# The expert-bias matmul of a graph network's mixture stage, from float32 to three bfloat16 parts

## The chip, the cores and the metric

The kernel runs on one core of a Trainium2 chip. The metric is the device time of one execution in microseconds (us). The kernel before took 3033.62 us, the median of 3 runs (3031.24 to 3037.5).

## What is computed

Two graph layers and two mixture-of-experts layers follow one another over 6250 nodes of 256 features. The change touches the first mixture layer only. Each node picks one of 32 experts, goes through that expert's two small matrices and gets that expert's two biases:

```python
idx = jnp.argmax(logits, axis=-1)
h = jax.nn.relu(jnp.einsum('nd,ndh->nh', xf, take(W1, idx)) + take(b1, idx))
out = jnp.einsum('nh,nhd->nd', h, take(W2, idx)) + take(b2, idx)      # 32 experts, b2 is 32 x 256
out = jax.nn.relu(out)
```

Before it stands a graph attention layer (each node gathers a row of 268 numbers for each of its incoming edges); behind it come the products of every node with 16 relation matrices, which the next graph layer gathers from.

## The kernel before, in words

The nodes are sorted by their number of edges and cut into 49 tiles of 128. The function `attention` does attention, the first mixture layer and the relation products in one stage, as a pipeline over pairs of tiles; there are 24 pairs and a last single tile. Each engine has its own program, and semaphores tie them:

- **GpSimd (POOL)** issues the gathers of edge rows, one indirect DMA for each edge column (L812), after two small ones for each tile (L788, L818). It may write the middle columns of a tile only when VectorE has summed the tile before (it waits on `summed`).
- **VectorE (DVE)** works on a tile: scores (L1181 to L1186), the weighted sum (L1212 to L1232), the new node row (L1274 to L1285). In the first tile of pair i it also finishes pair i-3 of the mixture layer (`finish`, L1138, which waits on `made`) and chooses the experts of pair i-2 (`choose`, L1118 to L1128, which waits on `routed`). `choose` writes `hot`, a one-hot row of 128 for each node.
- **ScalarE (ACT)** computes the exponentials of the scores (L855), the two copies of the turned one-hot matrix (`nots`, L885, and `ones`, L886), the relus (L896), and it copies out the relation products (L905). All of these stand in one fixed order, so an exponential comes after copies that wait for TensorE.
- **TensorE (PE)** takes for pair g, in this order: relation products of pair g-2 (L1056), the turn of `hot` (L1002), the first matrices of all experts with a mask from `nots` (L1021, L1015), the second matrices (L1039), the bias b2 as a product of `ones` and `b2` (L1044), more relation products, and the router of pair g+1 (L992).

The matmuls of float32 operands appear in the trace as two records each; those of bfloat16 operands (L1015, L1002) as one. `b2` is a 128 x 256 float32 tile whose first 32 rows hold the biases and whose other rows are zero, and `ones` is the one-hot matrix in float32, so the product picks a row for each node. It closes the accumulation of the pair's output, one matmul for each tile (49 in all).

The early pairs are written out by hand: in pair 1, behind its first tile (tile 2), VectorE waits for the weights (`w_in`) and calls `choose(0)`.

Of the kernel before, what the change touches and what calls it, by code (L numbers as in the profile page):

```python
# [16 lines left out]
F32 = mybir.dt.float32  # L17
BF16 = mybir.dt.bfloat16
I32 = mybir.dt.int32
U32 = mybir.dt.uint32  # L20
ALU = mybir.AluOpType
# [3 lines left out]
P = 128  # L25
N_NODES, N_EDGES, D = 6250, 100000, 256
# [32 lines left out]
E0, H0 = 32, 64  # L59
# [37 lines left out]
def spread(ap, axis, shape):  # L97

    return ap.unsqueeze(axis).broadcast_to(shape)
# [496 lines left out]
def attention(p: Program):  # L596
# [6 lines left out]
    nc, a = p.nc, p.a  # L603
# [3 lines left out]
    BANKS = BLOCKS // 2  # L607
    PT = 2 * P
    BIG = 2.0 ** 100
    HALF = BLOCKS // 2  # L610
    CHUNKS_T = RELS // 2
    CW = 2 * D
# [2 lines left out]
    with p.phase() as ctx:  # L615
        def sb(n, s, d):
            return ctx.enter_context(nc.sbuf_tensor(n, s, d))
# [26 lines left out]
        w2 = sb("mo_w2", [P, BLOCKS, D], F32)  # L644
        b1 = sb("mo_b1", [P, BLOCKS], F32)
        b2 = sb("mo_b2", [P, D], F32)
        rwt = sb("mo_rwt", [P, KD, E0], F32)
        rb = sb("mo_rb", [P, E0], F32)
        other = sb("mo_other", [P, E0, H0], BF16)
# [10 lines left out]
        expert = sb("mo_expert", [P, 2], F32)  # L660
        hot = sb("mo_hot", [P, 2, P], BF16)
        nots = sb("mo_nots", [P, PT], BF16)
        ones = sb("mo_ones", [P, PT], F32)
        ht = sb("mo_ht", [P, HALF, PT], F32)
        wr = sb("tr_wr", [P, KD, RELS * D], F32)
        xn2 = sb("tr_xn", [P, 2, D], F32)
# [11 lines left out]
            p.sem(f"gat_t_{x}") for x in ("at", "window", "idx", "rows", "scores", "p", "done", "steps", "begin"))  # L678
        w_in, set_in, set_turned, set_ready, other_ready, b2_cleared = (
            p.sem(f"mo_{x}") for x in ("w_in", "set_in", "set_turned", "set_ready", "other_ready", "b2_cleared"))  # L680
        W_LOADS = 5
        varied, rooted, warmed, normed, x_turned, copied, routed, chosen, one_turned, hot_ready, hidden, relued, made, taken = (
            p.sem(f"mo_{x}") for x in ("varied", "rooted", "warmed", "normed", "x_turned", "copied", "routed", "chosen",
                                       "one_turned", "hot_ready", "hidden", "relued", "made", "taken"))
# [49 lines left out]
        @block.sync  # L734
        def _(sp):
            flat = a["L0_gnn_bias"]
            sp.dma_start(bias[:], bass.AP(tensor=flat.tensor, offset=0, ap=[[0, P], [1, D]])).then_inc(bias_in, 16)
            sp.dma_start(rw[:], a["L0_ffn_router_w"]).then_inc(set_in, 16)
            sp.dma_start(b1_rows[:], a["L0_ffn_b1"].rearrange("(b e) h -> b (e h)", e=P // H0)).then_inc(set_in, 16)
            sp.dma_start(rb[:], bass.AP(tensor=a["L0_ffn_router_b"].tensor, offset=0, ap=[[0, P], [1, E0]])).then_inc(w_in, 16)  # L740
            sp.wait_ge(b2_cleared, 1)
            sp.dma_start(b2[0:E0, :], a["L0_ffn_b2"]).then_inc(w_in, 16)
            for k in range(KD):
                sp.dma_start(w1[:, k, :].rearrange("q (e h) -> q e h", h=H0),
                             a["L0_ffn_W1"][:, k * P:(k + 1) * P, :].rearrange("e q h -> q e h")).then_inc(w_in, 16)
            sp.dma_start(w2[:], a["L0_ffn_W2"].rearrange("e h d -> (e h) d").rearrange("(b f) d -> f b d", f=P)).then_inc(w_in, 16)
            sp.sem_inc(x_stored, 16 * RING)
            sp.wait_ge(x_taken, 4)
            for k in range(KD):
                sp.dma_start(wr[:, k, :].rearrange("q (r o) -> q r o", o=D),  # L750
                             a["L1_gnn_weight"][:, k * P:(k + 1) * P, :].rearrange("r q o -> q r o")).then_inc(wr_in, 16)
            sp.wait_ge(w_in, 16 * W_LOADS)
            sp.wait_ge(set_in, 32)
            sp.wait_ge(bias_in, 16)
            sp.wait_ge(wr_in, 16 * KD)
            moved = p.x_moved.rearrange("(t q) d -> q t d", q=P)
            table = p.transformed.rearrange("(t q r) d -> t q (r d)", q=P, r=RELS)

            def store(g):
                n = width(g)  # L760
                if n:
                    sp.wait_ge(taken, g + 1)
                    sp.wait_ge(x_stored, 16 * (g + RING))
                    p.alone(sp)
                    sp.dma_start(moved[:, bass.ds(2 * g, n), :], xr[:, bass.ds(slot(g) * 2, n), :]).then_inc(x_stored, 16)

            def store_chunks(g):
                for c in range(CHUNKS_T * width(g)):
                    sp.wait_ge(evacuated, g * 2 * CHUNKS_T + c + 1)
                    p.alone(sp)  # L770
                    sp.dma_start(table[bass.ds(2 * g + c // CHUNKS_T, 1), :, c % CHUNKS_T * CW:(c % CHUNKS_T + 1) * CW]
                                 .rearrange("o q c -> (o q) c"), trow[c % SLOTS_T][:]).then_inc(stored[c % SLOTS_T], 16)

            def pair(i):
                store(i - 3)
                store_chunks(i - 4)

            in_pairs(sp, pair, 5)
            for i in range(PAIRS, PAIRS + 5):
                pair(i)  # L780
            sp.wait_ge(x_stored, 16 * (PAIRS + 1 + RING))
            for s in range(SLOTS_T):
                sp.wait_ge(stored[s], 16 * NT * CHUNKS_T // SLOTS_T)
# [63 lines left out]
        def _(act):  # L847
# [40 lines left out]
            def relus(g, k):  # L888
                n = width(g)
                if n:  # L890
# [3 lines left out]
                    for h in range(2):  # L894
                        b = 2 * k + h
                        ins = act.activation(ht[:, b % HALF, 0:n * P], p.bank[2 + k % 2][:, h * PT:h * PT + n * P], ACT.Relu,  # L896
                                             bias=b1[:, b:b + 1])
# [62 lines left out]
        def _(pe):  # L960
# [70 lines left out]
            def outof(g, k):  # L1031
                n = width(g)
                if n:
                    if k == 0:
                        at_least(pe, taken, g)
                    pe.wait_ge(relued, g * BANKS + k + 1)
                    for u in range(n):
                        for b in range(2 * k, 2 * k + 2):
                            ins = pe.matmul(p.bank[4 + u][:, 0:D], ht[:, b % HALF, u * P:(u + 1) * P], w2[:, b, :],  # L1039
                                            start=(b == 0), stop=False)  # L1040
                    ins.then_inc(spent, 1)
                    if k == BANKS - 1:
                        for u in range(n):
                            ins = pe.matmul(p.bank[4 + u][:, 0:D], ones[:, u * P:(u + 1) * P], b2[:], start=False, stop=True)  # L1044
                        ins.then_inc(made, 1)

            def chunk(g, c):
# [35 lines left out]
            route(0)  # L1083
            pe.wait_ge(w_in, 16 * W_LOADS)
            in_pairs(pe, pair, 3, PAIRS - 1)
# [3 lines left out]
        @block.vector  # L1089
        def _(dve):  # L1090
            chain = Chain(p, dve, setup)
            dve.memset(b2[:], 0.0).then_inc(b2_cleared, 1)
            dve.memset(rows[:, WIDTH // 2:WIDTH - COLS1[0], :], 0.0).then_inc(cleared, 1)
            for u in range(2):
# [3 lines left out]
            chain(dve.memset(score[:], LOWEST))  # L1098
            chain(dve.tensor_copy(identb[:], p.ident[:]))
            dve.tensor_scalar(other[:], spread(p.ident[:, 0:E0], 2, [P, E0, H0]), BIG, None, ALU.mult).then_inc(other_ready, 1)  # L1100

            dve.wait_ge(cleared, 2)
            dve.wait_ge(placed, 1)
            dve.wait_ge(bias_in, 16)
            chain, chain_k = Chain(p, dve, step), Chain(p, dve, t_steps)
# [6 lines left out]
            def choose(g):  # L1112
                n = width(g)
                if not n:
                    return
                dve.wait_ge(routed, 1)
                dve.sem_inc(routed, -1)
                chain_c(dve.tensor_tensor(logits[:, 0:n, :], p.bank[1][:, 0:n * E0].rearrange("q (u e) -> q u e", e=E0),  # L1118
                                          spread(rb[:], 1, [P, n, E0]), ALU.add))
                for u in range(n):  # L1120
                    ins = dve.max(best[:, u, :], logits[:, u, :])
                chain_c(ins)
                for u in range(n):
                    ins = dve.max_index(best_i[:, u, :], best[:, u, :], logits[:, u, :])
                chain_c(ins)
                chain_c(dve.tensor_copy(expert[:, 0:n], best_i[:, 0:n, 0]))
                chain_c.back(CHOOSE_STEPS)
                dve.tensor_tensor(hot[:, 0:n, :], spread(expert[:, 0:n], 2, [P, n, P]),  # L1128
                                  spread(p.count[:], 1, [P, n, P]), ALU.is_equal).then_inc(chosen, 1)

            def finish(g):
                n = width(g)
# [39 lines left out]
            def tile(i, u, t):  # L1172
# [112 lines left out]
                chain(dve.bn_aggr(mom[:, u, 0:2], stats[:, u, :]))  # L1285
                chain.back(LAST_STEPS if i is PAIRS else STEPS)

            def pair(i):
                if isinstance(i, int) and i in (1, 2):
                    lagged(i)  # L1290
                    if i == 1:
                        dve.wait_ge(set_turned, 1)
                    norms(i)
                for u in range(2):
                    tile(i, u, 2 * i + u)
                    if isinstance(i, int) and i == 1 and u == 0:
                        dve.wait_ge(w_in, 16 * W_LOADS)
                        choose(0)

            in_pairs(dve, pair, LAG)  # L1300
# [841 lines left out]
```

## Time and profile before

| | us |
|---|---|
| median of 3 runs | 3033.62 |
| the profiled execution's own time | 3030.64 |
| its span | 3028.8 |
| TensorE busy | 2529.5 (84%) |
| GpSimd busy | 1947.3 (64%) |
| VectorE busy | 1785.2 (59%) |
| ScalarE busy | 906.6 (30%) |

The span is what the trace covers; the 1.84 us beside it lie outside. Busy shares are averages over stages of different kinds, so they don't say what a change in one stage is worth; for that the stage's own rows are read.

### The profile page before, as it was taken

The page shows a single profiled execution, that of the slowest core. Times are in us where ns is not written, and L with a number is a line of the kernel's source. Part 1 is how long each engine was busy: PE and PEld are TensorE (multiplying, and loading weights), DVE is VectorE, ACT ScalarE, POOL GpSimd, SP SyncE. Part 2 cuts the span into 40 slices and gives each one's busy share as a digit, 9 for nine tenths or more (in the row PEclk, how much of TensorE's full clock was granted, in tenths as well). Part 3 has the DMA queues.
Part 4 walks back from the last instruction along what each step waited for, and adds up shares of the span by engine and source line. Part 5 has one row for each costly group of instructions (what it writes and reads, how often), then busy time and mean ns, then how long its engine had stood idle before and what let it go on. Part 6 is the DMA issues. An engine that isn't in the chain of part 4 may idle for free. (4 is left out here: it accounts for less than half of the span.)

```text
span 3028.8 us, 39157 instructions
## 1 busy us (share of the span) xinstructions
PE 2529.5 (84%) x9508; PEld 1701.3 (56%) x9508; DVE 1785.2 (59%) x4152; ACT 906.6 (30%) x1799; POOL 1947.3 (64%) x1892
## 2 busy tenths in 40 slices
PE   4626999999999999998869953999999999940497
PEld 3515666666666666665546622666666666630265
DVE  6867665656566766666652016665556555444688
ACT  2312343334333433333223321333333333300321
POOL 6377746665667777787750027777777777776255
PEclk9858999999999999999989976999999999965699
DMA  7463545455545555555541265555556455443332
GB/s 247 115 191 93 149 143 150 137 157 151 152 141 165 163 157 156 164 171 153 153 123 70 82 218 183 152 156 156 150 155 184 143 147 150 142 121 99 123 123 69
DMA packets 257283, 443.01 MB, mean 146 GB/s; under 512 B 51178, under 2 KB 148066, under 8 KB 257186
## 3 DMA queue, kind: packets, MB, share of 16 engines
q0 software_dynamic: 84608, 232.41, 28.9%
q1 hardware_dynamic: 136626, 176.53, 16.9%
q10 hardware_dynamic: 35952, 33.04, 3.3%
q8 instruction: 29, 0.48, 0.1%
q14 instruction: 68, 0.56, 0.1%
HBM read 275.36 MB, written 166.45 MB: 146 GB/s over the span
## 5 line engine op out<-in xcount | busy, mean ns | idle before, releaser
L812 POOL DMA_INDIRECT gat_rows<-h_table,idx x799 | 902.9, 1130 | 374.9 <-issue 235.7
L1444 POOL DMA_INDIRECT rel_rows<-transformed,rel_idx x799 | 755.3, 945 | 468.0 <-issue 460.8
L1056 PE MATMUL bank<-tr_wr,tr_xt 128*128 128x512 f32 x1568 | 722.9, 601 | 51.1 <-ACT tr_row L905 46.2
L1056 PEld LDWEIGHTS bank<-tr_wr,tr_xt 128*128 128x128 f32 x1568 | 297.0, 192 | 334.0 <-issue 270.5
L905 ACT ACTIVATE tr_row<-bank 128x512 f32<-128x512 f32 x392 | 233.6, 597 | 661.5 <-PE bank L1056 636.2
L1499 PE MATMUL bank<-ex_xt,ex_w 128*128 128x512 f32 x896 | 420.2, 596 | 8.6 <-ACT ex_ht L1575 7.1
L1640 DVE SCALAR_TENSOR_TENSOR bank<-rel_rows,rel_now,bank 128x256 f32<-128x256 f32 x823 | 403.2, 490 | 40.3
L1021 PE MATMUL bank<-mo_xt,mo_w 128*128 128x256 f32 (+1 forms) x1600 | 408.9, 379 | 19.4 <-ACT mo_ht L896 17.7
L1508 PE MATMUL bank<-ex_w,ex_ht 128*128 128x256 f32 x1792 | 420.7, 380 | 0.0
L1508 PEld LDWEIGHTS bank<-ex_w,ex_ht 128*128 128x128 f32 x1792 | 341.6, 191 | 129.1 <-issue 93.6
L1039 PE MATMUL bank<-mo_w,mo_ht 128*128 128x256 f32 x1568 | 368.9, 381 | 5.3 <-ACT mo_ht L896 5.3
L1021 PEld LDWEIGHTS bank<-mo_xt,mo_w 128*128 128x128 f32 x1600 | 287.0, 193 | 111.3 <-issue 57.9
L1039 PEld LDWEIGHTS bank<-mo_w,mo_ht 128*128 128x128 f32 x1568 | 299.6, 191 | 55.5 <-issue 11.0
L1212 DVE TENSOR_TENSOR gat_rows<-gat_rows 128x1024 f32<-128x1024 f32 (+1 forms) x169 | 254.7, 1531 | 111.4 <-DVEq L1203 111.2
L1499 PEld LDWEIGHTS bank<-ex_xt,ex_w 128*128 128x128 f32 x896 | 171.1, 191 | 142.2 <-issue 121.3
L1575 ACT ACTIVATE ex_ht<-bank,ex_b 128x512 f32<-128x512 f32 x224 | 153.2, 686 | 275.6 <-ACTq L1574 275.6
L896 ACT ACTIVATE mo_ht<-bank,mo_b 128x256 f32<-128x256 f32 (+1 forms) x400 | 164.9, 464 | 229.2 <-PE bank L1021 198.2
L1217 DVE TENSOR_TENSOR gat_rows<-gat_rows 128x1056 f32<-128x1056 f32 x169 | 212.0, 1255 | 1.7
L1583 ACT ACTIVATE ex_y<-bank 128x256 f32<-128x256 f32 x224 | 85.8, 383 | 232.2 <-ACTq L1582 232.2
L1649 DVE CAST rel_idx<-win 128x32 int32 (+1 forms) x49 | 12.1, 246 | 216.2 <-DMA rel_rows<-transformed,rel_idx 213.2
L1532 PE MATMUL bank<-ms,rec 128*128 128x1 f32 x84 | 14.8, 308 | 137.3 <-DVEq L1723 97.9
L1181 DVE TENSOR_TENSOR gat_score<-gat_rows,gat_x 128x256 f32<-128x256 f32 x49 | 30.6, 625 | 140.7 <-DMA gat_rows<-h_table,idx 122.1
(296 smaller groups left out, 2252.4 us busy)
## 6 DMA issues: line engine op xcount, KB each, us to landing
transformed<-tr_row SPq DMA_DIRECT2D x392, 256.0 KB, 2.3
ys<-ex_y ACTq DMA_DIRECT2D x224, 128.0 KB, 2.0
gat_rows<-h_table,idx POOLq DMA_INDIRECT x799
rel_rows<-transformed,rel_idx POOLq DMA_INDIRECT x799
ex_w<-L_ffn_W SPq DMA_DIRECT2D x16, 512.0 KB, 12.1
ff_ye<-ys SPq DMA_DIRECT2D x14, 512.0 KB, 7.4
h_table<-hrow SPq DMA_DIRECT2D x49, 132.0 KB, 2.6
records<-xa SPq DMA_DIRECT2D x49, 132.0 KB
```

The costliest lines, as they stand in the source:

```text
L812: pool.indirect_dma_start(out=rows[:, column(u, j), :], out_offset=None, in_=p.h_table[:], in_offset=bass.IndirectOffsetOnAxis(ap=idx[u][: ...
L896: ins = act.activation(ht[:, b % HALF, 0:n * P], p.bank[2 + k % 2][:, h * PT:h * PT + n * P], ACT.Relu, bias=b1[:, b:b + 1])
L905: act.activation(trow[c % SLOTS_T][:], p.bank[6 + c % 2][:], ACT.Copy).then_inc(evacuated, 1)
L1021: ins = pe.matmul(to[h], w1[:, kd, b * P:(b + 1) * P], xt[:, kd, 0:n * P], start=(h == 0 and kd == 0), stop=(h == 1 and kd == KD - 1))
L1039: ins = pe.matmul(p.bank[4 + u][:, 0:D], ht[:, b % HALF, u * P:(u + 1) * P], w2[:, b, :], start=(b == 0), stop=False)
L1056: ins = pe.matmul(p.bank[6 + c % 2][:], xt2[:, k, u * P:(u + 1) * P], wr[:, k, m * CW:(m + 1) * CW], start=(k == 0), stop=(k == KD - 1))
L1212: dve.tensor_tensor(m[:, :, :, 0:HEAD_DIM], m[:, :, :, 0:HEAD_DIM], m[:, :, :, HEAD_DIM:HW].broadcast_to([P, COLS[s], HEADS, HEAD_DIM]), A ...
L1217: dve.tensor_tensor(total, total, columns(u, JCOL, 2 * JCOL) if s == 0 else part(s), ALU.add).then_inc(summing, 1)
L1444: pool.indirect_dma_start(out=rows[:, column(u, j), :], out_offset=None, in_=p.transformed[:], in_offset=bass.IndirectOffsetOnAxis(ap=idx[ ...
L1499: ins = pe.matmul(p.bank[3 + n % 2][:], w1[:, e, k, f * P:(f + 1) * P], xt[:, k, :], start=(k == 0), stop=(k == KD - 1))
L1508: ins = pe.matmul(p.bank[5 + m % 3][:, 0:D], ht[:, e % 2 * F + f, j * P:(j + 1) * P], w2[:, e * F + f, :], start=(f == 0), stop=(f == F - 1))
L1640: return dve.scalar_tensor_tensor(total, row, w, total, ALU.mult, ALU.add)
```

## The change

The bias product is made of bfloat16 operands. So that no digit is lost, `b2` is split into three bfloat16 tiles whose sum is the float32 value (the value rounded, the remainder rounded, the remainder of that); they stand below one another in one 128 x 256 tile, `b2_parts`, in rows 0 to 31, 32 to 63 and 64 to 95. The one-hot row of a node then needs three ones, which `choose` gets by comparing with `expert_of` (0 to 31, three times, and -1) where it compared with the count 0 to 127. One bfloat16 matmul thus adds all three parts. The mask from `nots` multiplies rows that are zero beyond 32, so the further ones do not reach it.

The parts are computed on VectorE (`split_b2`), behind the wait for the weights and ahead of `choose(0)`. b2 is loaded three times, by three DMAs on their own semaphore.

```diff
+            dve.memset(b2_parts[:], 0.0)
             dve.memset(b2[:], 0.0).then_inc(b2_cleared, 1)
...
+            chain(dve.memset(expert_of[:], -1.0))
+            for part in range(PARTS_B):
+                ins = dve.tensor_copy(expert_of[:, part * E0:(part + 1) * E0], p.count[:, 0:E0])
+            chain(ins)
...
-        ones = sb("mo_ones", [P, PT], F32)
+        ones = sb("mo_ones", [P, PT], BF16)
...
-            sp.dma_start(b2[0:E0, :], a["L0_ffn_b2"]).then_inc(w_in, 16)
+            for part in range(PARTS_B):
+                sp.dma_start(b2[part * E0:(part + 1) * E0, :], a["L0_ffn_b2"]).then_inc(b2_in, 16)
...
+                        if isinstance(g, int) and g == 0:
+                            pe.wait_ge(b2_ready, 1)
                         for u in range(n):
-                            ins = pe.matmul(p.bank[4 + u][:, 0:D], ones[:, u * P:(u + 1) * P], b2[:], start=False, stop=True)
+                            ins = pe.matmul(p.bank[4 + u][:, 0:D], ones[:, u * P:(u + 1) * P], b2_parts[:], start=False, stop=True)
...
                 dve.tensor_tensor(hot[:, 0:n, :], spread(expert[:, 0:n], 2, [P, n, P]),
-                                  spread(p.count[:], 1, [P, n, P]), ALU.is_equal).then_inc(chosen, 1)
+                                  spread(expert_of[:], 1, [P, n, P]), ALU.is_equal).then_inc(chosen, 1)
...
+            def split_b2():
+                split = Chain(p, dve, b2_split)
+                dve.wait_ge(b2_in, 16 * PARTS_B)
+                for part in range(PARTS_B):
+                    split(dve.tensor_copy(b2_part[:], b2[:]))
+                    split(dve.tensor_copy(b2_parts[part * E0:(part + 1) * E0, :], b2_part[part * E0:(part + 1) * E0, :]))
+                    if part < PARTS_B - 1:
+                        split(dve.tensor_tensor(b2[:], b2[:], b2_part[:], ALU.subtract))
+                dve.sem_inc(b2_ready, 1)
...
                         dve.wait_ge(w_in, 16 * W_LOADS)
+                        split_b2()
                         choose(0)
```

A `split(...)` step waits for its own end before the next one starts.

On VectorE, behind tile 2 (mo_b stands for the tile `b2`), the program before had:

```order
L1285 BN_AGGR mo_mom<-mo_stats 128x2
L1118 TENSOR_TENSOR mo_logits<-bank,mo_rb 128x64
L1121 MAX mo_best<-mo_logits 128x8 x2
L1124 MAX_INDEX mo_best_i<-mo_best,mo_logits 128x8 x2
L1126 CAST mo_expert<-mo_best_i 128x2
L1128 TENSOR_TENSOR mo_hot<-mo_expert,count 128x256
```

At the same place now (`b2_part` is mo_b_part, `b2_parts` is mo_b_parts):

```order
L1298 BN_AGGR mo_mom<-mo_stats 128x2
L1305 CAST mo_b_part<-mo_b 128x256
L1306 COPY mo_b_parts<-mo_b_part 32x256
L1308 TENSOR_TENSOR mo_b<-mo_b,mo_b_part 128x256
L1305 CAST mo_b_part<-mo_b 128x256
L1306 COPY mo_b_parts<-mo_b_part 32x256
L1308 TENSOR_TENSOR mo_b<-mo_b,mo_b_part 128x256
L1305 CAST mo_b_part<-mo_b 128x256
L1306 COPY mo_b_parts<-mo_b_part 32x256
L1131 TENSOR_TENSOR mo_logits<-bank,mo_rb 128x64
L1134 MAX mo_best<-mo_logits 128x8 x2
```

Eight instructions stand between tile 2 and the choice for pair 0. They run once.

On TensorE, at the end of pair 0, before:

```order
L1039 MATMUL bank<-mo_w,mo_ht 128x256 x12
L1044 MATMUL bank<-mo_b,mo_ones 128x256 x2
L992 MATMUL bank<-mo_rwt,mo_xt 128x32 x4
L1002 MATMUL bank<-mo_identb,mo_hot 128x128 x2
```

and now:

```order
L1045 MATMUL bank<-mo_w,mo_ht 128x256 x12
L1052 MATMUL bank<-mo_b_parts,mo_ones 128x256 x2
L998 MATMUL bank<-mo_rwt,mo_xt 128x32 x4
L1008 MATMUL bank<-mo_identb,mo_hot 128x128 x2
```

Nothing moves there; the bias product has other operands.

## Rows read from the trace of the kernel before

**Rows 1.** Busy time by stage; each pair of numbers is busy us and instructions.

```profile
core 0: us, PE busy (x) PEld busy (x) DVE busy (x) ACT busy (x) POOL busy (x), PEclk, DMA share, GB/s
...
142.70:285.00 142.30, 45.44 (x199) 37.01 (x199) 95.93 (x198) 28.12 (x47) 110.76 (x98) 0.67 0.53 149
285.00:1286.00 1001.00, 998.47 (x3848) 671.89 (x3848) 634.41 (x1276) 360.81 (x695) 679.64 (x608) 1.00 0.52 151
1286.00:1577.00 291.00, 243.26 (x913) 160.28 (x912) 175.55 (x309) 83.82 (x166) 227.10 (x194) 0.94 0.52 150
1577.00:1788.00 211.00, 201.44 (x719) 123.33 (x719) 35.08 (x82) 76.24 (x148) 0.00 (x0) 0.98 0.25 94
```

**Rows 2.** Timeline of TensorE: start, length over all, instruction, [idle before <- releaser].

```profile
909.94 1.03 PE L1044 MATMUL bank<-mo_b,mo_ones 128*128 128x256 f32 x4
...
961.93 0.38 PE L1015 MATMUL bank<-mo_nots,mo_other 128*128 128x256 bf16 x2
962.15 1.03 PE L1021 MATMUL bank<-mo_xt,mo_w 128*128 128x256 f32 x4
...
969.91 1.03 PE L1044 MATMUL bank<-mo_b,mo_ones 128*128 128x256 f32 x4
970.78 3.60 PE L1056 MATMUL bank<-tr_wr,tr_xt 128*128 128x512 f32 x8
```

**Rows 3.** Timeline of POOL, its waits in the stretch 930 to 1060.

```profile
934.49 0.94 POOL L812 DMA_INDIRECT gat_rows<-h_table,idx  x1 [5.14 <-DVEq L1233]
...
994.35 0.94 POOL L812 DMA_INDIRECT gat_rows<-h_table,idx  x1 [1.54 <-DVEq L1233]
996.90 0.94 POOL L788 DMA_INDIRECT w_buf<-pairs,w_at  x1 [1.61 <-issue]
...
1054.64 0.94 POOL L812 DMA_INDIRECT gat_rows<-h_table,idx  x1 [0.36 <-issue]
...
1057.70 0.94 POOL L788 DMA_INDIRECT w_buf<-pairs,w_at  x1 [0.87 <-issue]
```

**Rows 4.** Timeline of VectorE, the choice in two pairs.

```profile
915.80 0.23 DVE L1118 TENSOR_TENSOR mo_logits<-bank,mo_rb 128x64 f32<-128x64 f32 x1 [2.49 <-DVEq L1117]
...
975.77 0.23 DVE L1118 TENSOR_TENSOR mo_logits<-bank,mo_rb 128x64 f32<-128x64 f32 x1 [1.42 <-DVEq L1117]
```

**Rows 5.** Timeline, VectorE and TensorE, at the last gather and behind it.

```profile
1573.79 0.62 DVE L1181 TENSOR_TENSOR gat_score<-gat_rows,gat_x 128x256 f32<-128x256 f32 x1 [23.86 <-DMA gat_rows<-h_table,idx]
...
1577.81 6.67 PE L1056 MATMUL bank<-tr_wr,tr_xt 128*128 128x512 f32 x8 [23.97 <-ACT tr_row L905]
...
1629.23 0.76 DVE L1138 SCALAR_TENSOR_TENSOR tr_x<-bank,tr_x 128x256 f32<-128x256 f32 x2 [24.77 <-PE bank L1044]
```

**Rows 6.** Timeline, VectorE and TensorE, in the first pairs.

```profile
211.61 0.23 DVE L1118 TENSOR_TENSOR mo_logits<-bank,mo_rb 128x64 f32<-128x64 f32 x1 [0.29 <-DVEq L1117]
...
249.55 0.24 DVE L1176 TENSOR_SCALAR gat_mask<-gat_place,info 128x32 f32<-128x32 f32 x1 [1.79 <-issue]
252.20 0.62 DVE L1181 TENSOR_TENSOR gat_score<-gat_rows,gat_x 128x256 f32<-128x256 f32 x1 [2.41 <-DMA gat_rows<-h_table,idx]
...
261.65 0.23 DVE L1118 TENSOR_TENSOR mo_logits<-bank,mo_rb 128x64 f32<-128x64 f32 x1 [5.45 <-DVEq L1117]
...
285.40 2.07 PE L1021 MATMUL bank<-mo_xt,mo_w 128*128 128x256 f32 x4 [16.56 <-ACT mo_ht L896]
```

**Rows 7.** Timeline, POOL and VectorE, gathers issued beside VectorE work.

```profile
147.72 1.80 POOL L812 DMA_INDIRECT gat_rows<-h_table,idx  x1 [0.30 <-issue]
147.91 0.23 DVE L1099 CAST mo_identb<-ident 128x128 bf16<-128x128 f32 x1
148.17 1.23 DVE L1100 TENSOR_SCALAR mo_other<-ident 128x2048 bf16<-128x2048 f32 x1
...
179.10 0.42 DVE L1184 TENSOR_TENSOR gat_score<-gat_score,gat_mask 128x256 f32<-128x256 f32 x1
...
203.82 1.25 DVE L1217 TENSOR_TENSOR gat_rows<-gat_rows 128x1056 f32<-128x1056 f32 x1
203.89 2.00 POOL L812 DMA_INDIRECT gat_rows<-h_table,idx  x1 [0.30 <-issue]
```

More of the change, by code:

```diff
@@ L609, in attention @@
     BIG = 2.0 ** 100
+    PARTS_B = 3
     HALF = BLOCKS // 2
@@ L646, in attention @@
         b2 = sb("mo_b2", [P, D], F32)
+        b2_part = sb("mo_b2_part", [P, D], BF16)
+        b2_parts = sb("mo_b2_parts", [P, D], BF16)
+        expert_of = sb("mo_expert_of", [P, P], F32)
         rwt = sb("mo_rwt", [P, KD, E0], F32)
@@ L680, in attention @@
             p.sem(f"mo_{x}") for x in ("w_in", "set_in", "set_turned", "set_ready", "other_ready", "b2_cleared"))
-        W_LOADS = 5
+        W_LOADS = 4
+        b2_in, b2_ready, b2_split = (p.sem(f"mo_{x}") for x in ("b2_in", "b2_ready", "b2_split"))
         varied, rooted, warmed, normed, x_turned, copied, routed, chosen, one_turned, hot_ready, hidden, relued, made, taken = (
```

## The prediction

> **What bounds the kernel now.** The page says TensorE 84% busy over the whole span. The bias product lives only in the attention stage, from about 143 to 1788 us, so I read busy time by stage first [rows 1]. From 285 to 1286 TensorE is busy 998.47 of 1001 us: it is the bound. From 1286 to 1577 it is busy 243.26 of 291 us: something else sets the pace. From 1577 to 1788 GpSimd does nothing and TensorE is busy 201.44 of 211 us: TensorE again.
>
> Then the waits, to see who hands the pace to whom. GpSimd issues all gathers and can run ahead of nobody, so its own gaps tell where it is held. An unheld gather starts 0.30 us behind the last one [rows 7]. In the pair around 934 it waits 5.14 us for VectorE's sum, around 994 1.54 us, and around 1054 only 0.36 [rows 3]; the pattern 0.36 and 0.87 stands once more 60 us later, and after that I find no gap over 0.31 us up to the last gather. VectorE in turn waits for TensorE's router in these pairs: 2.49 us before the choice at 915.80, 1.42 at 975.77 [rows 4], and then no longer. So TensorE paces everyone up to about 994 to 1114; from there the gathers run at GpSimd's own speed until the last one lands at 1573.79, where VectorE has waited 23.86 us and TensorE restarts at 1577.81 after 23.97 us idle [rows 5]. Behind that VectorE waits 24.77 us for the bias product of pair 22 itself [rows 5].
>
> The pieces of this chain say which of the 49 bias products count: those before GpSimd comes loose, and those after 1577. What TensorE saves between is swallowed by the 23.97 us of idle time.
>
> **What one bias product saves.** A pair's two products are 4 records, from 969.91 to the next instruction's start at 970.78, 0.87 us, or 0.216 a record [rows 2]; their shown length of 1.03 includes a tail that the next overlaps. Two bfloat16 matmuls of the same 128x256 shape take from 961.93 to 962.15, 0.22 us, and the float32 ones behind them start at once [rows 2]. So 0.87 - 0.22 = 0.65 us a pair, 0.32 for the last single tile. If everything counted, 24 x 0.65 + 0.32 = 15.9 us.
>
> **Pairs 1 to 12.** TensorE's bias products stand 59.97 us apart (909.94 and 969.91 [rows 2]); counting back, the one at 969.91 is pair 12's, and from the restart at 285.40 [rows 6], in pair 1, TensorE runs without an idle gap. The wait of 1.42 us at 975.77 is released behind that product. Its floor, as in the pairs after, is about 0.3 us, so 1.1 us is real, which one pair's 0.65 does not use up: GpSimd at 994.35 comes earlier by all of 12 x 0.65 = 7.8 us.
>
> **Pairs 13 and 14.** At 1054.64 GpSimd was held by little: 0.36 - 0.30 and, at 1057.70, 0.87 - 0.30 [rows 3], together 0.63 us, and as much a pair later. TensorE would bring the release 0.65 earlier each time, but GpSimd gains only what it was held. That is between 0 (if 0.57 of it is work, not wait) and 1.26 us; the gap of 0.87 comes just behind a held gather, as 1.61 does behind 1.54 [rows 3], so I take it as part of the holding: 1.2 us.
>
> **Pairs 15 to 21.** Nothing: GpSimd's gathers hide it. If that cover were gone it would be 7 x 0.65 = 4.5 us more.
>
> **Pairs 22, 23 and the last tile.** TensorE is the chain: 0.65 + 0.65 + 0.32 = 1.6 us.
>
> **The split, and pair 0.** Eight instructions, each waited for, are added before the choice at 211.61 [rows 6]. The two subtractions have a like in the 128x256 two-input operation, 0.42 us [rows 7]. The three casts have none of their size: 0.23 is the nearest, for half of it, and 0.42 the other end. The three copies of 32x256 lie between 0.12 (an estimate, half of the 0.23, for they move bfloat16 only) and 0.42. With 0.04 between steps that is 0.84 + 0.69 + 0.36 + 0.3 = 2.2 us at least and 3.7 at most; I take 2.7, nearer the small ones since these are bfloat16 results. VectorE comes to its next tile but one at 249.55 + 2.7 = 252.25 and then needs another 0.4 for the mask; before, it sat 2.41 us there until the gather landed, and started at 252.20 [rows 6]. So most of the delay is covered by the gather and 0.1 to 1.5 us are left, I take 0.5. That instruction leads through the exponential to TensorE's last matmuls of pair 0. Against it stands pair 0's own saving, 0.65, for VectorE waits 5.45 us for what stands right behind that product at 261.65 [rows 6]. TensorE's restart at 285.40 hangs on VectorE from there. Net -0.65 + 0.5, call it -0.1, within -0.6 and +0.9. The wait that is added on TensorE (once, pair 0) is for a value that is ready before the first matmul of pair 0, because it stands ahead of the choice that this matmul needs; behind it would queue the router of pair 1, but it costs nothing. Loading b2 three times, the two memsets and the three copies for `expert_of` fall before the first tile's rows have landed, for which VectorE waits anyway. ScalarE's copy into `ones` writes less and I count it the same, as its sibling into `nots` is already bfloat16. The choice compares the same number of elements.
>
> **What the extra VectorE work does to GpSimd.** A gather's issue takes 0.95 us alone and 1.80 beside the cast of 0.23 and the conversion of 1.23 us [rows 7]. By that row the new casts and copies can slow one or two gathers, together by less than their own length, say 0.3 to 1 us; it acts in parallel with VectorE's delay on the same landing at 252.20, so it is inside the 0.1 to 1.5.
>
> A gather also takes 2.00 us beside a two-input operation of 1.25 us [rows 7]. The Trainium skill (SBUF — State Buffer, Who interferes with whom) says that copies and casts in a 2-port mode block the making of descriptors, and that `tensor_tensor` has no such mode and did not stall it. By that rule the two subtractions would be free for GpSimd and only the six copies count. The trace disagrees on the second half; the rule would take at most the subtractions' part off, and leave the sum where it is.
>
> **Sum.** 7.8 + 1.2 + 0 + 1.6 + 0.1 = 10.7 us off the profiled execution's 3030.64, so 3019.9. The median of the runs shown is 2.98 us higher; from it, 3033.62 - 10.7 = 3022.9, which I give as 3023.0. For the likeliest case by itself, with pairs 13 and 14 at 0 to 1.26 and the start at -0.6 to +0.9, the gain is 8.5 to 11.3, so 3022 to 3025, and with the runs' own spread 3019 to 3027.
>
> **The rivals.**
> *All of it counts* (3033.6 - 15.9 = 3017.7). It would need GpSimd's gathers to be held by TensorE all the way, for instance through ScalarE, whose exponentials stand behind TensorE's results. Against it: the 23.97 us of TensorE idle time [rows 5]. Chance 0.08.
> *The delay of the start passes through.* If the landing at 252.20 is itself late because GpSimd was slowed by the split and by the copies before tile 0, the 3.7 us and another 1 us are paid in full where the sum has 0.5: gain 10.7 - 4.2 = 6.5, less the uncertain 1.2 = 5.3, so 3027 to 3028. For it: GpSimd is busy 110.76 us of the 142.30 in that stretch [rows 1], and the rest is the 0.30 between its gathers. Against it: the instructions are short. Chance 0.13.
> *The pace was never the matmul time.* The pair's 59.97 us could be set by ScalarE copying out relation products, or by their stores; then 0.65 us turn into idle time each pair. For it: the copies and TensorE alternate on two banks. Against it: 998.47 busy of 1001 [rows 1], no gap. 3033 us, chance 0.09.
> *Slower.* GpSimd sets 1117 to 1571. How many of its gathers fall beside VectorE's long operations and take 2.00 instead of 0.95 us [rows 7] depends on how the two engines stand to each other, and with TensorE 10 us earlier VectorE's mixture work falls elsewhere in a tile. One more slow gather in each of the 13 tiles of that stretch costs 13 x 1.05 = 13.7 us, which outweighs 10.7: 3033.6 + 3.0 = 3036.6. It decides from 11 such gathers on. Against it: the long operations follow the tile's landing, so that they fall on the same gathers. Chance 0.08.
> The forecast has 0.62.
>
> **How the numbers follow.** What a measurement of this kernel can tell from no change is about 0.2%, 6 us. Faster by more: the forecast 0.60 of its 0.62, the first rival 0.08, half of the second 0.06, in all 0.74. Within: the rest of those, 0.02 + 0.07, and the third with 0.08, 0.17. Slower: 0.09, which is the fourth and a little of the third. The range from 3017 to 3031.5 takes in the forecast, the first two rivals and the way to the third, and leaves out no more than 2 in 10.
>
> **What would show it.** The bias product (98 records before) has 49 records about 0.11 us apart. TensorE's bias products of pairs 2 to 12 stand 59.3 us apart. GpSimd's waits near 994 fall to about 0.9 and at 1054 vanish. The last gather lands about 9 us earlier, TensorE's idle time there is longer by some 5 us, and the stage ends 10 to 11 us earlier. The restart of TensorE at 285.40 moves by less than 1 us. The prediction is wrong if the pairs keep 59.97 us, if the last landing moves by less than 6 us, or if the stretch from GpSimd's last hold to the last landing is longer than before.

## The result and the profile after

The changed kernel takes 3027.68 us, the median of 8 runs (3024.86 to 3031.23), against 3035.31 us (3031.24 to 3037.5) for the kernel before in the same measurement: a ratio of 0.9972, with a 95% interval of 0.9963 to 0.9981. By this ratio the change takes 8.5 us off (5.8 to 11.2), where 10.7 were forecast; the two medians lie 7.6 us apart. In absolute terms 3023.0 us were forecast from a kernel before of 3033.62 us, and the kernel before stood 1.7 us higher in this measurement. The profiled execution took 3028.91 us with a span of 3027.1; one execution is up to 4 us off its median either way, so the spans of two single ones say little about the change, and the stage is read instead.

The same windows, cut where the new trace has the same events (last pair without a gap, last gather, end of the stage) [rows 1]:

```profile
core 0: us, PE busy (x) PEld busy (x) DVE busy (x) ACT busy (x) POOL busy (x), PEclk, DMA share, GB/s
...
285.00:1217.00 932.00, 928.11 (x3587) 619.93 (x3585) 592.67 (x1198) 338.21 (x650) 636.90 (x567) 1.00 0.52 152
1217.00:1574.00 357.00, 304.31 (x1130) 198.45 (x1130) 213.22 (x386) 105.87 (x209) 279.65 (x237) 0.93 0.52 149
1574.00:1783.00 209.00, 199.29 (x714) 121.30 (x714) 35.07 (x82) 76.43 (x148) 0.00 (x0) 0.98 0.25 95
```

TensorE's gapless stretch ends 69 us earlier, one pair and the saving of the others; the stretch paced by the gathers is that much longer.

TensorE's timeline [rows 2]:

```profile
903.60 0.38 PE L1052 MATMUL bank<-mo_b_parts,mo_ones 128*128 128x256 bf16 x2
903.82 1.02 PE L1064 MATMUL bank<-tr_wr,tr_xt 128*128 128x512 f32 x2
...
962.93 0.38 PE L1052 MATMUL bank<-mo_b_parts,mo_ones 128*128 128x256 bf16 x2
```

Two records, 0.22 us to the next instruction, and pairs 59.33 us apart where they were 59.97. Pair 12's product starts 6.98 us earlier.

GpSimd's waits, and VectorE's before the choice of the same pair [rows 3, 4]:

```profile
927.27 0.95 POOL L818 DMA_INDIRECT gat_rows<-h_table,idx  x1 [2.83 <-DVEq L1246]
...
987.11 0.95 POOL L818 DMA_INDIRECT gat_rows<-h_table,idx  x1 [0.36 <-issue]
989.66 0.95 POOL L794 DMA_INDIRECT w_buf<-pairs,w_at  x1 [1.60 <-issue]
```

```profile
968.15 0.23 DVE L1131 TENSOR_TENSOR mo_logits<-bank,mo_rb 128x64 f32<-128x64 f32 x1 [0.65 <-DVEq L1130]
```

GpSimd comes loose at 987 to 990, 7.2 us earlier; the holds near 1054 and 1114 are gone. The wait near 994 is down from 1.54 to 0.36, where the forecast said 0.9. VectorE's wait has shrunk from 1.42 to 0.65. Neither size can be leaned on: in a second trace of each kernel (below) GpSimd's wait at this place is 1.54 before and 2.84 after, and VectorE's 1.61 and 2.04. It is the moment at which GpSimd comes loose that repeats, within 0.8 us.

The end of the gathers and what follows [rows 5]:

```profile
1570.60 0.62 DVE L1194 TENSOR_TENSOR gat_score<-gat_rows,gat_x 128x256 f32<-128x256 f32 x1 [24.25 <-DMA gat_rows<-h_table,idx]
...
1574.63 6.12 PE L1064 MATMUL bank<-tr_wr,tr_xt 128*128 128x512 f32 x8 [24.93 <-ACT tr_row L911]
...
1624.85 0.75 DVE L1151 SCALAR_TENSOR_TENSOR tr_x<-bank,tr_x 128x256 f32<-128x256 f32 x2 [23.59 <-PE bank L1052]
```

The last gather lands only 3.19 us earlier. Of 7.2 us at the start of the free stretch (from there to the last landing nothing holds GpSimd for long) 4 are lost in it. The forecast had such a loss only as a rival. The stage ends at 1783.48 against 1788.81 (first matmul of the next), 5.3 us earlier. TensorE's last idle gap is 24.93 us long, only 1.0 longer, where some 5 were forecast; its idle time from 285 us to the restart is up by 6.3 us (50.3 to 56.6, from the windows), and the rest of it lies in smaller gaps ahead of the last one.

The first pairs, with the split [rows 6]:

```profile
211.82 0.29 DVE L1305 CAST mo_b_part<-mo_b 128x256 bf16<-128x256 f32 x1 [0.22 <-DVEq L93]
212.15 0.35 DVE L1306 COPY mo_b_parts<-mo_b_part 32x256 bf16<-32x256 bf16 x1
212.53 0.43 DVE L1308 TENSOR_TENSOR mo_b<-mo_b,mo_b_part 128x256 f32<-128x256 f32 x1
...
214.83 0.23 DVE L1131 TENSOR_TENSOR mo_logits<-bank,mo_rb 128x64 f32<-128x64 f32 x1 [0.26 <-DVEq L1130]
...
252.98 0.62 DVE L1194 TENSOR_TENSOR gat_score<-gat_rows,gat_x 128x256 f32<-128x256 f32 x1 [0.32 <-DMA gat_rows<-h_table,idx]
```

The choice comes 3.22 us later (0.27 of it was there before the split), and in this pair of traces the delay is covered but for 0.78: VectorE's wait of 2.41 us for the gather has become 0.32.

### The profile page after: what moved, and what is told of

It reads as the page before. It is cut to its first block and busy times, and to the rows that moved or that the text cites. A ratio compares the mean times of both kernels' runs of the same rounds, so it can differ in the third digit from the quotient of the medians.

```text
span 3027.1 us, 39077 instructions
## 1 busy us (share of the span) xinstructions
PE 2522.1 (83%) x9459; PEld 1686.3 (56%) x9459; DVE 1783.9 (59%) x4165; ACT 907.4 (30%) x1799; POOL 1961.2 (65%) x1892
```

## The experiments

Eleven more kernels ran, each against the kernel before in the same measurement. Their traces give, for the attention stage (us; "loose" is the first issue of the tile in which GpSimd was last clearly held, 996.90 in the kernel before; "blocked" sums what the 389 issues from there on took over 0.945 each; "held" sums gaps over 0.30 each, with the gap of some 1.6 us just ahead of "loose" among them, so that 1.3 of every value, 1.5 in "padded more", lies before that point). Blocked times are good to some 0.3 us:

| kernel | ratio to before (95%) | restart in pair 1 | loose | blocked | held | last landing | stage end |
|---|---|---|---|---|---|---|---|
| before | | 285.40 | 996.90 | 88.4 | 2.8 | 1573.79 | 1788.81 |
| before, again | 1.0001 (0.9992, 1.0010) | 284.80 | 996.59 | 89.3 | 2.8 | 1574.46 | 1788.94 |
| after | 0.9972 (0.9963, 0.9981) | 283.98 | 989.66 | 93.1 | 1.7 | 1570.60 | 1783.48 |
| after, again | 0.9970 (0.9959, 0.9982) | 284.06 | 988.90 | 92.5 | 1.5 | 1568.67 | 1781.37 |
| split early | 0.9965 (0.9952, 0.9979) | 285.22 | 989.81 | 93.0 | 1.7 | 1570.61 | 1783.88 |
| padded, all pairs | 1.0002 (0.9993, 1.0011) | 283.09 | 994.76 | 89.7 | 2.7 | 1573.00 | 1787.17 |
| padded from pair 13 | 0.9975 (0.9966, 0.9984) | 285.26 | 990.14 | 90.9 | 2.8 | 1569.53 | 1784.09 |
| padded to pair 12 | 0.9998 (0.9989, 1.0007) | 284.12 | 995.83 | 90.0 | 2.1 | 1573.91 | 1786.51 |
| padded more, all pairs | 1.0056 (1.0043, 1.0070) | 285.07 | 1006.43 | 90.8 | 3.0 | 1585.74 | 1803.14 |
| bias on 16 columns | 0.9964 (0.9951, 0.9978) | 283.89 | 987.51 | 91.1 | 1.5 | 1565.88 | 1778.13 |
| memset 512, odd tiles | 0.9983 (0.9974, 0.9992) | 283.78 | 988.07 | 96.0 | 1.7 | 1571.73 | 1784.16 |
| memset 256, odd tiles | 0.9971 (0.9959, 0.9982) | 283.23 | 987.80 | 91.3 | 1.5 | 1566.42 | 1779.54 |
| memset 512, even tiles | 0.9982 (0.9973, 0.9991) | 283.48 | 988.67 | 94.7 | 1.6 | 1570.69 | 1783.67 |

**Both kernels again** (no edit).

> The kernel before, unchanged, for a second trace. Both theories (the size of the gain is the kernel's; the size of it in one trace is chance) expect a ratio of 1.000 within 0.001. What it tells: how far the stretch in which the gathers run free (from 994.35, where GpSimd was last held, to the last landing at 1573.79, 579.4 us) and the stretch behind the stage's end repeat in the same kernel. If the changed kernel's 4 us longer free stretch (579 against 583) is the phase of VectorE against the gathers, this run repeats 579.4 within 1 us; if it is chance, it differs by 2 us or more.

> The changed kernel, unchanged, for a second trace. Ratio 0.997. If the free gathers are slowed by how VectorE now stands to them, the stretch is again 4 us longer than in the kernel before; if that was chance, it comes nearer. TensorE's restart in pair 1 is expected at 284.0 us again, for it hangs on fixed steps.

The kernel before repeats its free stretch within 1.0 us (994.04 to 1574.46), the changed one has it 2 to 4 us longer in both traces (and in the next experiment's). TensorE's restart repeats at 284.06. Blocked time is 88.4 to 90.0 us in the four traces in which TensorE keeps the old pace up to pair 12, and 90.9 to 93.1 in the five of the new pace without a memset (both sets are in the table). So the longer stretch goes with the changed timing, by 1 to 5 us.

**The split moved** ahead of the first tile:

```diff
-                        split_b2()
                         choose(0)
...
+            split_b2()
             in_pairs(dve, pair, LAG)
```

> The split of b2 moved ahead of the first tile, into VectorE's wait for the first gather. Theory A (TensorE keeps its clock in pair 0 because VectorE's delay shortens its idle time before the last matmuls): with the delay gone that idle time is 5.3 us again, the last 8 records of pair 0's second product take 3.5 us in place of 2.0, and TensorE restarts in pair 1 at about 284.8, 0.8 later than in the changed kernel, though VectorE does less there. Theory B (the split is a pure cost of 0.8 us on the landing): the restart is 0.8 earlier, at 283.2. Total time is the same within what can be measured for both.

```profile
256.47 3.41 PE L1045 MATMUL bank<-mo_w,mo_ht 128*128 128x256 f32 x8 [5.54 <-ACT mo_ht L902]
...
285.22 1.22 PE L1027 MATMUL bank<-mo_xt,mo_w 128*128 128x256 f32 x2 [14.20 <-ACT mo_ht L902]
```

The changed kernel has at the same two places:

```profile
257.08 1.99 PE L1045 MATMUL bank<-mo_w,mo_ht 128*128 128x256 f32 x8 [1.58 <-ACT mo_ht L902]
...
283.98 1.65 PE L1027 MATMUL bank<-mo_xt,mo_w 128*128 128x256 f32 x3 [13.78 <-ACT mo_ht L902]
```

Without the split in VectorE's way TensorE starts its last product of pair 0 earlier, at 256.47, but behind 5.54 us of idle time, and the 8 records take 3.41 us in place of 1.99 behind 1.58 us. The granted clock in the stretch is 0.59 of full speed (256.4 to 260), near the lower of its two levels (1.2 GHz, 0.50), against 1.00, the upper one (2.4 GHz), from 257 to 259. The restart in pair 1 is 1.2 us later than in the changed kernel. So this pair of traces went as theory A said, but the effect does not come every time. In the three traces without the split at that place (kernel before twice, split early) the 8 records took 3.41 to 3.57 us behind 3.13 to 5.54 of idle time. In the ten with it they took 1.99 or 2.00 in eight, behind 1.52 to 3.04, and 3.16 and 3.03 in the other two (the changed kernel's second trace and "padded from pair 13", behind 3.42 and 3.41). And the restart does not follow the clock alone: 284.06 and 285.26 in those two. That the delay pays for itself each time is not shown. In time the two versions can't be told apart.

**Padding.** Products against a tile of zeros, in front of each bias product (the expectations say behind), give TensorE its old load back without anything else being undone:

```diff
+                            for more in range(3 if padded[0] else 0):
+                                pe.matmul(p.bank[4 + u][:, 0:D], ones[:, u * P:(u + 1) * P], nought[:], start=False, stop=False)
                             ins = pe.matmul(p.bank[4 + u][:, 0:D], ones[:, u * P:(u + 1) * P], b2_parts[:], start=False, stop=True)
```

`padded` is set for all pairs, from pair 13 on, or up to pair 12 (TensorE's loop is cut in two there); with 7 in place of 3 it is twice the old load.

> The changed kernel with three more bfloat16 products against zeros behind each bias product, so that a pair's bias again costs TensorE 0.87 us, with the split, the three loads and the wait left in. If the gain is TensorE's 0.65 us a pair: pairs 59.98 us apart, ratio to the kernel before 1.000 (within 0.001). If something else of the change makes the gain (three loads, the smaller tile, the place of the instructions): 0.997 as in the changed kernel. If the split cost what its rival said (4.7 us), 1.0015.

```profile
907.51 0.49 PE L1056 MATMUL bank<-mo_nought,mo_ones 128*128 128x256 bf16 x3
907.83 0.27 PE L1057 MATMUL bank<-mo_b_parts,mo_ones 128*128 128x256 bf16 x1
907.94 0.49 PE L1056 MATMUL bank<-mo_nought,mo_ones 128*128 128x256 bf16 x3
908.27 0.27 PE L1057 MATMUL bank<-mo_b_parts,mo_ones 128*128 128x256 bf16 x1
908.38 1.88 PE L1069 MATMUL bank<-tr_wr,tr_xt 128*128 128x512 f32 x4
```

0.87 us from 907.51 to 908.38, pairs 59.98 apart, ratio 1.0002. Within the 3 us that the interval leaves either way, all of the gain is TensorE's time in the bias product, and the split, the loads and the wait cost nothing.

> Three more products against zeros behind each bias product, in pairs 13 to 24 only; pairs 0 to 12 as in the changed kernel. Theory A (what counts is what TensorE saves before GpSimd comes loose near 990, and behind the last gather): TensorE's product of pair 12 at 962 to 963, GpSimd loose at 987, last landing at 1569 to 1571 as in the changed kernel, the stage's end 1.6 us later than there; ratio 0.9975. Theory B (every product counts alike): half of the gain, ratio 0.9985.

```profile
1047.44 0.94 POOL L819 DMA_INDIRECT gat_rows<-h_table,idx  x1 [0.36 <-issue]
...
1050.51 0.94 POOL L795 DMA_INDIRECT w_buf<-pairs,w_at  x1 [0.86 <-issue]
```

The ratio is the 0.9975 of theory A. With pairs 13 and 14 slow again, the two small holds of the kernel before are back (0.36 and 0.86), while the last landing, at 1569.53, is as early as in the changed kernel. What TensorE saves from pair 13 on does not move the last gather, and that takes in the 1.2 us forecast for pairs 13 and 14: they are lost as held time (2.8 against 1.7 and 1.5) and come back, in this trace, as less blocked time (90.9 against 93.1 and 92.5).

> The same in pairs 0 to 12 only; pairs 13 to 24 as in the changed kernel. Theory A: TensorE's product of pair 12 at 968 to 970, last landing between 1572 and 1574 as before, the stage's end 1.6 to 2.8 us earlier than before, by the tail alone; ratio 0.9993. Theory B: ratio 0.9985.

Landing 1573.91, stage end 2.3 us earlier than before, ratio 0.9998 (0.9993 expected, inside the interval; 0.9985 outside): the saving from pair 13 on is worth its tail. The landing is no earlier than before, though pairs 13 and 14 are fast here. Together the two halves show where the gain is made.

> Seven more products against zeros in all pairs, so that a pair's bias costs TensorE 1.73 us, 0.87 more than before: pairs 60.85 apart. Theory A: GpSimd is held by TensorE up to about 1114 (pair 14) and loose after, last landing 11 to 12 us later than before, near 1585, the tail 2 us more; ratio 1.0045. Theory B (all 24.5 pairs count): 21 us, ratio 1.007. On the gathers: the time that they lose beside VectorE's work (over 0.945 us each, from the 996.9 tile on) was 88.4 to 89.7 us in three traces at the old pace and 92.5 to 93.1 in three at the new one; if being held keeps them clear of VectorE, it is at or below 88.4 here, if it is only chance, anywhere from 88 to 93.

```profile
979.43 0.27 PE L1057 MATMUL bank<-mo_b_parts,mo_ones 128*128 128x256 bf16 x1
...
1040.29 0.27 PE L1057 MATMUL bank<-mo_b_parts,mo_ones 128*128 128x256 bf16 x1
```

Pairs 60.86 apart; landing 12.0 us later than before, stage end 14.3 later, ratio 1.0056 (17 us, 13 to 21) against 1.0045 expected, an interval that holds theory B's 1.007 too. The landing is A's, and it decides. On the gathers, "at or below 88.4" is wrong: 90.8.

**The bias on 16 columns** (what it leaves out stands in the expectation):

> The changed kernel with the bias product on its first 16 of 256 columns only; the bias of the other columns is left out. A pair costs TensorE some 0.1 to 0.2 us less still. Theory A: the early pairs pass 12 x 0.1 to 12 x 0.2 on, so far as GpSimd is still held near 987 (it was held by 0.06 and 1.3 us), then nothing: last landing within 1.5 us of the changed kernel's, ratio 0.996 to 0.997. Theory B (all counts): ratio 0.9955.

The pairs are 59.25 apart, only 0.08 less. GpSimd comes loose 2.2 us earlier than in the changed kernel, of which the pace explains 0.9, but the landing is 4.7 and 2.8 us earlier than in its two traces. That misses the expectation: the free stretch itself was shorter, by 2.0 and 1.4 us of blocked time.

**What blocks a gather.** All 13 rows of the table obey one sum: landing minus loose = 485.5 to 486.1 us + blocked + held. This is bookkeeping, for 389 issues of 0.945 us with gaps of 0.30 are 484.3 us by themselves; what it tells is that nothing else varies. The last gather lands 2.8 to 3.0 us behind its issue in all 13 traces, and 75 issues of the 389 take over 1.5 us in each. A gather is blocked beside VectorE's weighted sum: in the ten traces without a memset the first one issued behind its start ends 3.10 to 3.13 us after that start, whether issued 0.07 or 1.2 us behind it, and the next three take 2.00 each, beside the shorter sums. Those issued 0.00 to 0.04 us behind slipped in (eight cases in these traces), as the one below. In the kernel before and in the changed one, the same tile:

```profile
1068.04 2.33 DVE L1212 TENSOR_TENSOR gat_rows<-gat_rows 128x2048 f32<-128x2048 f32 x1 [2.37 <-DVEq L1203]
...
1068.05 0.95 POOL L812 DMA_INDIRECT gat_rows<-h_table,idx  x1 [0.30 <-issue]
1069.30 1.89 POOL L818 DMA_INDIRECT gat_x<-records,w_at  x1 [0.30 <-issue]
```

```profile
1059.77 2.29 DVE L1225 TENSOR_TENSOR gat_rows<-gat_rows 128x2048 f32<-128x2048 f32 x1 [2.42 <-DVEq L1216]
...
1059.95 2.94 POOL L818 DMA_INDIRECT gat_rows<-h_table,idx  x1 [0.30 <-issue]
```

In the first the gather at 1068.05 slips in (0.95 us) and the next, 1.26 us behind the sum's start, takes 1.89. In the second it is issued 0.18 us behind and takes 2.94. The first gather behind the start of a sum stands 0.90 and 0.92 us behind it in the two traces of the kernel before, in the mean of 17 tiles, and 0.68 in both of the changed one. 17 x 0.23 = 3.9 us, near the 4.0 by which blocked time is longer in the mean of the traces. To move it on purpose, a memset of no use was put ahead of the sum:

```diff
+                if u == 1 and not isinstance(i, int):
+                    dve.memset(pause[:], 0.0)
                 in_order(dve, n, item, last)
```

In the short version the memset clears `b2`, which nothing reads any more.

> The changed kernel with one memset of 512 columns (an estimate of 0.55 us from the 0.28 us of 264 columns) on VectorE, of no use, just ahead of the weighted sum in every odd tile from pair 4 on. In ten traces the first gather issued behind the start of that sum ends 3.11 us after the start, however early it was issued, so it loses the less the later it comes; late odd tiles have it 0.49 us behind. Theory P (the place of the sum against the gathers' raster of 1.25 us is what varies): 0.55 later, the gather at 0.49 slips in before the sum, and the next comes 1.2 behind it: 0.7 us saved in each late odd tile, 3 to 6 us over the free stretch, last landing 3 to 6 us earlier than in the changed kernel (1570.6 and 1568.7), ratio 0.9955. Theory C (chance or something else): the landing stays, or VectorE's extra 0.55 us a tile makes it later.

> The same with 256 columns, half as long (0.27 us). Theory P: the gather comes 0.2 us behind the sum's start where it came 0.49, so 0.3 us more are lost in each late odd tile, though less work is added than in the run with twice the length: last landing 1 to 3 us later than in the changed kernel, ratio 0.9978. Theory C: between the changed kernel and the run with twice the length.

> The memset of 512 columns in the even tiles. There the late tiles have the gather 1.21 us behind the sum's start, the best place. Theory P: it comes 0.65 behind, 0.55 us more are lost in each late even tile: last landing 2 to 5 us later than in the changed kernel, ratio 0.9983. Theory C: as in the run with the odd tiles.

```profile
1307.31 0.48 DVE L1245 MEMSET mo_pause<- 128x512 f32 x1
1307.71 2.23 DVE L1226 TENSOR_TENSOR gat_rows<-gat_rows 128x2048 f32<-128x2048 f32 x1
...
1308.36 2.39 POOL L819 DMA_INDIRECT gat_rows<-h_table,idx  x1 [0.30 <-issue]
```

In another odd tile of the same trace:

```profile
1448.29 0.48 DVE L1245 MEMSET mo_pause<- 128x512 f32 x1
1448.30 3.43 POOL L819 DMA_INDIRECT gat_rows<-h_table,idx  x1 [0.31 <-issue]
1448.69 3.36 DVE L1226 TENSOR_TENSOR gat_rows<-gat_rows 128x2048 f32<-128x2048 f32 x2
```

Two of three go against theory P, and the third has the landing at the edge of what P said (0.1 and 2.0 us later) with P's ratio. The long memset in the odd tiles made the landing 1.1 and 3.1 us later than in the two traces of the changed kernel, the short one 2.2 to 4.2 earlier, just the other way round.

The traces show why the long one failed. It did put the sum later behind VectorE's step before it (2.52 to 2.56 us in the last five odd tiles, 1.97 to 2.07 in the changed kernel). But a gather that is issued ahead of the sum while the memset runs does not slip in. The one above is issued 0.39 us before the sum starts and takes 3.43 us. So it went in six of the nine odd tiles (3.09 to 3.49 us), and in all 13 such cases of the three memset runs (one of them issued 0.05 us ahead of the memset): each ended 3.04 to 3.06 us behind the sum's start. Where no memset stands ahead, a gather issued in the last 0.5 us before a sum took 0.94 to 1.15 us in all 13 traces. In the other three odd tiles the gather came 0.65 us behind the start. The first slow gather of the nine odd tiles thus took 3.04 us in the mean, against 2.67 in the changed kernel; 9 x 0.37 = 3.3 us, near the 2.9 by which blocked time is longer. In the free stretch no gather was issued while a short memset ran. The short one did put late odd gathers at 0.22 us and 2.82 us long, as P said, and the stretch was shorter all the same, for other tiles fell better.

The sum of blocked and held time still gives every landing. What sets the blocked time of a version is not something these runs let one foretell: that the changed kernel's gathers stand nearer to the sums is shown, why they do is not.

## Why the prediction was right, and where it was not

*TensorE paces to pair 12, and passes its saving on.* Right. 0.65 us a pair, 59.33 apart; pair 12's product 6.98 us earlier, GpSimd loose 7.2 us earlier where 7.9 were forecast (pair 0 with its -0.1 and 12 pairs), and 7.7 in the second traces. Of the 1.42 us gained at the restart 0.55 were left at pair 2's bias product: TensorE waited 1.02 us at 325.9 in this trace and not in the other, so it was not quite without gaps there.

*Pairs 13 and 14 give 1.2 us.* Right for the hold: held time fell from 2.8 to 1.7 and 1.5 us, and with padding from pair 13 it was 2.8 again. That the landing gains by it is not shown: with the hold back it came as early.

*Pairs 15 to 21 give nothing.* Right by the two halves of the padding.

*The tail gives 1.6 us.* From last landing to stage end: 215.0 and 214.5 before, 212.9, 212.7 and 213.3 in the three unpadded kernels of the new pace, 1.8 less in the mean.

*Pair 0 nets -0.1.* The parts were near (the split 2.9 us where 2.7 were taken, 0.78 left uncovered where 0.5 were), but one was missing: behind the shorter idle time TensorE ran the last 8 records in 1.99 us, not 3.54. -0.65 + 0.78 - 1.55 = -1.42, the restart at 283.98, further off than the 1 us of the forecast. The clock was not in the sum at all. In the second trace of the changed kernel it was not kept (3.16 us behind 3.42 idle), the restart came at 284.06 all the same, for the gather had landed earlier (251.26, against 251.51 in the second trace of the kernel before, so nothing of the split was left uncovered). There the restart moved by 0.74.

*The free gathers keep their speed.* This step failed. It stood in the sum as the landing following the loose point one to one, with the loss only as the rival "slower" (13.7 us). It measured 4.0 us of blocked time in the mean of three traces against two (92.9 against 88.9), with the number of slow gathers unchanged, 75 in each: not one more slow gather in a tile, as that rival had it, but the first one longer. By the forecast's own tests it was wrong: the last landing moved by 3.2 us, and by 5.8 in the second traces, where at least 6 were asked and 9 expected, the free stretch was longer than before, and the stage ended 5.3 and 7.6 us earlier, not 10 to 11. 7.3 + 1.2 - 4.0 + 1.8 = 6.3, near the 6.0 us by which the stage's end moved in the mean (1782.9 against 1788.9).

By the ratios the changed kernel is 8.5 and 9.1 us faster, 2.5 to 3 more than the stage's end moved in the traces; both intervals (5.8 to 11.2 and 5.5 to 12.4) hold 6.0. Behind the stage, where nothing is changed, the traces of the kernel before need 1240.0 and 1242.0 us up to their end and those of the changed one 1240.5 to 1244.2, so the difference isn't found there; it may be the scatter of so few traces. It is not settled. That the measured time came nearer to the forecast than the stage did is therefore no merit of the forecast: in the stage 10.7 stood against 6.

The rival *all of it counts* is out by padding from pair 13 and by the doubled load; *the pace was never the matmul time* by 59.33 and by full padding; *the start's delay passes through* by the restart and by full padding (1.0015 lies above its interval).

The Trainium skill (SBUF — State Buffer, Who interferes with whom) says that `tensor_tensor` was not seen to stall DMA, since the making of descriptors needs the write interface. The rows above speak against it once more: a gather's issue of 2.94 us lies wholly under two-input sums of 2.29 and 1.2 us. The prediction left out another sentence of the same section, by which a VectorE instruction with two SBUF inputs contends with a GpSimd instruction that reads SBUF. By that one the subtractions would not have been free. Here the trace agrees with it, for a gather reads its indices (`idx`) from SBUF; whether that read is what is held no run shows.

## What to carry to other kernels

A saving on the pacing engine counts only up to the point at which the next one comes loose, and again behind the point at which it is waited for: find both in the gaps of the next engine, and count instructions between them, not in all. When an engine comes loose earlier it runs in another phase against its neighbours, and where they block each other that alone made the blocked time differ by up to 5 us here (88.4 to 93.1 without the memsets); give it room in the range. A wait read in one trace need not repeat in the next, the time at which an engine comes loose does so better. To test where a saving counts, put the load back with products against zeros in part of the loop, rather than undo the change.

## What was not expected of the hardware

- The same work of TensorE took 2 us or over 3, by the gap ahead of it: 8 float32 records of 256 columns took 1.99 us behind 1.58 us of idle time, and 3.41 and 3.54 behind 5.54 and 5.25, at a granted clock of 1.00 against 0.59 and 0.57 around them. A delay of 3 us on VectorE went with the short gap in most traces, not in all.
- GpSimd's issue of a gather, 0.95 us alone, is held beside VectorE's two-input sums: the first behind their start ends 3.10 to 3.13 us after it (ten traces), whether issued 0.1 or 1.2 us behind; the following ones take 2.00 each. With a memset just ahead of the sum, one issued while the memset runs is held as well, up to 3.49 us, though beside a memset of 3.63 us alone (143.96 in the kernel before) two issues took 0.96 and 0.94.
- Four bfloat16 products of 128x256 take as long as one float32 product of that shape (0.43 us), weight loads included, with no cost at the change between the two.
